# Two of seven Strassen forms rebuilt on VectorE, and exponentials moved behind the Silu

### What is the reference?

```python
xn = _layernorm(x)
# attention branch: sparse causal offsets (0..32, 48, 64, ..., 1536), 16 heads
alpha = softmax(q . k[t - offset] / 8 + pos_bias)
a = xn + (sum(alpha * v[t - offset]) * gate) @ w_out        # q, k, v, gate from the rms-normed xn
a = a + (silu(rms(a) @ w_ffn_gate) * (rms(a) @ w_ffn_up)) @ w_ffn_down
# wide branch: D = 1024, hidden = 4096
h = silu(xn @ w1.T * s1) * (xn @ w2.T * s2)
h = gelu(h @ h1.T * h1_s)                                   # 4096 x 4096
h = gelu(h @ h2.T * h2_s)                                   # 4096 x 4096
out = x + a + h @ w3.T * w3_s
```

### Which lines change?

The spill keeps five forms (B11, B21, B22, T1, T3) and `d_frm` shrinks to five. The reloads come in the order B11, T1, B22, T3, B21, each still behind the product that frees its tile. T2 = B22 - T1 and T4 = B21 - T2 are made by VectorE in five pieces of 1536 columns each; the products of step 16 wait for pieces. The second layer has its forms in other tiles: T2 in that of the old T4, T4 in that of the old B22, B22 in that of the old T2. In the steps of the first layer VectorE makes two forms of output instead of four. On ScalarE the copies of a point stay ahead of the Silu in the W steps, and the exponentials of the point go behind it.

```diff
 NEG = -1.0e30
 FORMS = ("B11", "B21", "B22", "T1", "T2", "T3", "T4")
 ORDER = ("B11", "T1", "T2", "T3", "B21", "T4", "B22")
+KEPT = ("B11", "B21", "B22", "T1", "T3")
+RELOAD = ("B11", "T1", "B22", "T3", "B21")
 T_AT = {"T1": 1, "T3": 2, "T2": 3, "T4": 4}
 QUARTER = {"A11": 0, "A12": 1, "A21": 2, "A22": 3}
 DENSE = 128
...
 
 
     st1 = ExitStack()
-    s_F = {}
-    for f in ("B11", "T1", "T2", "T3", "B21", "T4"):
-        s_F[f] = sb(st1, f"s_F{f}", [128, 16 * 512], BF16)
+    s_slot = [None] * 7
+    for k in (0, 1, 5, 3, 4, 2):
+        s_slot[k] = sb(st1, f"s_F{k}", [128, 16 * 512], BF16)
     s_blk = sb(st1, "s_blk", [128, 3 * 2048], BF16)
     s_stB = sb(st1, "s_stB", [128, 4 * 512], BF16)
     s_stA = sb(st1, "s_stA", [128, 4 * 512], BF16)
     s_tm = sb(st1, "s_tm", [128, 3 * 512], F32)
-    s_F["B22"] = sb(st1, "s_FB22", [128, 16 * 512], BF16)
+    s_slot[6] = sb(st1, "s_F6", [128, 16 * 512], BF16)
+    s_F = [dict(zip(ORDER, s_slot)), dict(zip(ORDER, [s_slot[k] for k in (0, 1, 5, 3, 4, 6, 2)]))]
     blk = [s_slab[:, i * 2048:(i + 1) * 2048] for i in range(6)] + [s_blk[:, i * 2048:(i + 1) * 2048] for i in range(3)]
     tA = {f: s_stA[:, i * 512:(i + 1) * 512] for i, f in enumerate(("G12", "B11", "B21", "B22"))}
-    tB = {f: s_stB[:, i * 512:(i + 1) * 512] for i, f in enumerate(("T1", "T2", "T3", "T4"))}
+    tB = {f: s_stB[:, i * 512:(i + 1) * 512] for i, f in enumerate(("T1", "T3"))}
     t1, t2, t3 = (s_tm[:, i * 512:(i + 1) * 512] for i in range(3))
     s_ksp = [sb(st1, f"s_ksp{i}", [128, NSP * 512], BF16) for i in range(2)]
     s_qu = [sb(st1, f"s_qu{i}", [128, 256], BF16) for i in range(2)]
...
         last = g % 32 == 15
         return 5 * g + {"P1": 1, "C11": 2, "C22": 4 if last else 3, "C21": 3 if last else 4, "C12": 5}[what]
 
+    def n_up(r, j):
+
+        return 98 * r + 4 * j
+
     def n_t(g):
 
-        return 4 * (32 * (g // 32) + 16 + g % 32)
+        return n_up(g // 32, 16) + 2 * (g % 32)
+
+    def t_made(g):
+
+        return n_t(g) + (2 if g % 32 < 15 else 4)
 
     spA, spB = {}, {}
     nA = nB = 0
...
         def product(g, bank, what, form, start=True):
             wt = blk[b_h[g, what]]
             r, i = g // 32, g % 32
-            if i == 16:
+            if i == 16 and form in KEPT:
                 t.wait_ge(q_F[form], 16 * (r + 1))
             for j in range(16):
+                if i == 16 and form not in KEPT and j < 15 and j % 3 == 0:
+                    t.wait_ge(v_r, 10 * r + (5 if form == "T4" else 0) + j // 3 + 1)
                 if i == 0 and j >= 14:
                     if form == "B11":
                         t.wait_ge(v_f, 2 * (32 * r + 2 * j) + 1)
                     elif form[0] == "B":
                         t.wait_ge(v_f, 2 * (32 * r + 2 * j + 1) + (1 if form == "B21" else 2))
                     else:
-                        t.wait_ge(v_t, 4 * (32 * r + j) + T_AT[form])
+                        t.wait_ge(v_t, n_up(r, j) + T_AT[form])
                 if i == 16 and j == 15:
                     if form[0] == "B":
                         t.wait_ge(a_h, a_out(g - 1, "C" + form[1:]))
                     else:
                         t.wait_ge(v_t, n_t(g - 1) + T_AT[form])
-                mm = t.matmul(bank, wt[:, j * 128:(j + 1) * 128], s_F[form][:, j * 512:(j + 1) * 512],
+                mm = t.matmul(bank, wt[:, j * 128:(j + 1) * 128], s_F[i // 16][form][:, j * 512:(j + 1) * 512],
                               start=(start and j == 0), stop=(j == 15), skip_group_check=not start)
             mm.then_inc(t_h, 1)
 
...
         def forms(n0, g11, g12, g21, g22, out):
             v.tensor_sub(out["T1"], g12, g11).then_inc(v_t, 1)
             v.tensor_sub(out["T3"], g22, g12).then_inc(v_t, 1)
+            if "T2" not in out:
+                return
             v.wait_ge(v_t, n0 + 1)
             v.tensor_sub(out["T2"], g22, out["T1"]).then_inc(v_t, 1)
             v.wait_ge(v_t, n0 + 3)
             v.tensor_sub(out["T4"], g21, out["T2"]).then_inc(v_t, 1)
 
-        def in_place(i):
-
-            return {f: s_F[f][:, i * 512:(i + 1) * 512] for f in FORMS}
+        def in_place(layer, i):
+
+            return {f: s_F[layer][f][:, i * 512:(i + 1) * 512] for f in FORMS}
+
+        def rebuild(r, form, less):
+            n0 = 10 * r + (5 if form == "T4" else 0)
+            of = "B21" if form == "T4" else "B22"
+            v.wait_ge(t_h, 7 * (32 * r + 15) + (7 if form == "T4" else 6))
+            v.wait_ge(q_F[of], 16 * (r + 1))
+            if less in KEPT:
+                v.wait_ge(q_F[less], 16 * (r + 1))
+            for c in range(5):
+                cs = slice(c * 1536, (c + 1) * 1536)
+                if less not in KEPT:
+                    v.wait_ge(v_r, 10 * r + c + 1)
+                v.tensor_sub(s_F[1][form][:, cs], s_F[1][of][:, cs], s_F[1][less][:, cs]).then_inc(v_r, 1)
 
         def gated(r, oc):
             v.wait_ge(t_f, tg(r, oc, 1))
             v.wait_ge(a_f, 32 * r + oc + 1)
             if r and oc == 0:
                 v.wait_ge(q_spA, spA[31])
-            F = in_place(oc // 2)
+            F = in_place(0, oc // 2)
             for b in range(2):
                 dst = F["B2" + "12"[b]] if oc & 1 else (tA["G12"] if b else F["B11"])
                 v.scalar_tensor_tensor(dst, p_f[1][:, b * 512:(b + 1) * 512], cst(C_S2 + oc),
...
 
         def forms_up(r, j):
             v.wait_ge(v_f, 2 * (32 * r + 2 * j + 1) + 2)
-            F = in_place(j)
-            forms(4 * (32 * r + j), F["B11"], tA["G12"], F["B21"], F["B22"], F)
+            F = in_place(0, j)
+            forms(n_up(r, j), F["B11"], tA["G12"], F["B21"], F["B22"], F)
 
         def forms_h(g):
             i = g % 32
...
                     v.wait_ge(q_spB, spB[g - 1])
                 forms(n_t(g), tA["B11"], tA["G12"], tA["B21"], tA["B22"], tB)
             else:
-                F = in_place(15)
+                F = in_place(1, 15)
                 forms(n_t(g), F["B11"], tA["G12"], F["B21"], F["B22"], F)
 
         def release(waits):
...
             attend(p0)
             if 0 < i <= 16:
                 forms_h(g - 1)
+            if i == 16:
+                rebuild(r, "T2", "T1")
             sum_late(g)
             attend(p0 + 1)
             v.wait_ge(t_h, 7 * g + 3)
...
             if i:
                 v.wait_ge(a_h, a_out(g - 1, "C22"))
             v.tensor_add(t3, X, t2).then_inc(v_e, 1)
+            if i == 16:
+                rebuild(r, "T4", "T2")
             attend(p0 + 3)
             if i < 31:
                 sums_early(g + 1)
...
                 a.wait_ge(t_av, u)
             a.activation(s_PT[:, :], p_PT[:, :], AF.Copy).then_inc(a_pt, 1)
 
-        def attend(point):
+        copies, exponentials = ("qkcopy", "ptcopy", "gcopy"), ("exps",)
+
+        def attend(point, kinds=copies + exponentials):
             for (what, u) in att_a.get(point, ()):
+                if what not in kinds:
+                    continue
                 if what == "qkcopy":
                     qkcopy(u)
                 elif what == "exps":
...
             if what == "C12":
                 dst = tA["G12"]
             elif i == 15:
-                dst = s_F["B" + what[1:]][:, 15 * 512:16 * 512]
+                dst = s_F[1]["B" + what[1:]][:, 15 * 512:16 * 512]
             else:
                 dst = tA["B" + what[1:]]
             a.activation(dst, src, AF.Gelu, scale=cst(col)).then_inc(a_h, 1)
...
             if i:
                 a.wait_ge(q_spA, spA[g - 1])
                 if i <= 16:
-                    a.wait_ge(v_t, n_t(g - 1) + 4)
+                    a.wait_ge(v_t, t_made(g - 1))
             elif g:
                 a.wait_ge(q_spA, spA[g - 1])
             hidden(g, "C11", pA)
...
         for s, (kind, r, i) in enumerate(STEPS):
             if kind == "W":
                 for n in range(4):
-                    attend(first_point[s] + n)
+                    attend(first_point[s] + n, copies)
                     if n % 2 == 0:
                         silu(r, 2 * i + n // 2)
+                    attend(first_point[s] + n, exponentials)
             else:
                 pair(32 * r + i, s)
         for (what, u) in after(att_a):
...
                 s.wait_ge(a_h, a_out(g, "C21"))
                 dst = d_frm[r].ap().rearrange("f p (j t) -> p f j t", j=16)
                 s.dma_start(dst[:, 0:3, i, :], s_stA[:, 512:2048].rearrange("p (f t) -> p f t", f=3)).then_inc(q_spA, 16)
-                s.wait_ge(v_t, n_t(g) + 4)
-                s.dma_start(dst[:, 3:7, i, :], s_stB[:, :].rearrange("p (f t) -> p f t", f=4)).then_inc(q_spB, 16)
+                s.wait_ge(v_t, t_made(g))
+                s.dma_start(dst[:, 3:5, i, :], s_stB[:, 0:1024].rearrange("p (f t) -> p f t", f=2)).then_inc(q_spB, 16)
             elif i > 15:
                 s.wait_ge(a_h, a_out(g, "C12"))
                 s.dma_start(d_hid[r].ap()[:, (i - 16) * 2048:(i - 15) * 2048], s_stA[:, :]).then_inc(q_spA, 16)
 
         def reload(r, k):
```

(12 more changed lines are left out.)

### Where does the old version spend its time?

The page is one execution under the profiler, slowest core; times in us unless marked ns, Lnnn a source line. Parts: engine busy times, 40 slices in busy tenths (PEclk is TensorE's granted clock), DMA queues, the critical chain, the costliest instruction groups (busy, mean ns, idle before and its releaser), DMA issues.

```text
span 3409.3 us, 45958 instructions; the slowest of 8 cores (3387.8 to 3409.3 us)
## 1 busy us (share of the span) xinstructions
PE 3211.7 (94%) x16088; PEld 1470.8 (43%) x16088; DVE 1873.4 (55%) x2420; ACT 936.9 (27%) x1656; POOL 205.9 (6%) x384
## 2 busy tenths in 40 slices
PE   5999998999997999998999999899998799999999
PEld 2444444444443444443444444344443344444444
DVE  3532377777775676757778777557764013211122
ACT  3544333322322233333333233223322001111100
POOL 0000000000000000000000000000000000000000
PEclk9999999999998999999999999999999899999999
DMA  8853355578779667675557777876677986544367
GB/s 192 205 155 111 100 115 103 110 148 164 154 159 242 151 132 149 135 155 106 107 110 151 156 160 161 213 175 141 134 147 186 209 237 184 135 76 75 71 155 176
DMA packets 244398, 506.56 MB, mean 149 GB/s; under 512 B 36160, under 2 KB 162000, under 8 KB 234320
## 3 DMA queue, kind: packets, MB, share of 16 engines
q0 software_dynamic: 54720, 234.38, 40.0%
q1 hardware_dynamic: 189456, 269.25, 25.8%
HBM read 626.48 MB, written 104.10 MB: 214 GB/s over the span
## 4 chain that ended last, share of the span: by engine, by line
PE 78%; DMA 10%; DVE 5%; issue 3%; ACT 3%; SPq 1%; DVEq 0%; another core or an unknown queue 0%; ACTq 0%; POOLq 0%
PE p_f L657 38%; PE p_f L766 19%; PE p_gm L527 9%; PE p_f L635 8%; PE p_o L711 2%; DMA s_slab<-h_in 2%; DMA s_xx<-x_in 1%; DMA s_FB<-d_frm 1%; DMA s_FT<-d_frm 1%; DMA s_R<-d_hid 1%; ACT s_P L1202 1%; DMA d_g<-s_gs 1%; DMA s_x<-x_in 1%; DVE s_FB L973 1%; PE p_PT L587 1%
## 5 line engine op out<-in xcount | busy, mean ns | idle before, releaser
L657 PE MATMUL p_f<-s_FT,s_slab 128*128 128x512 bf16 x2736 | 614.7, 381 | 18.2 <-DMA s_FT<-d_frm 16.9
L657 PE MATMUL p_f<-s_FB,s_slab 128*128 128x512 bf16 x2048 | 468.2, 383 | 14.1 <-DMA s_FB<-d_frm 14.0
L657 PEld LDWEIGHTS p_f<-s_FT,s_slab 128*128 128x128 bf16 x2736 | 265.1, 98 | 331.8 <-issue 24.4
L527 PE MATMUL p_gm<-s_wm,s_xa 128*128 128x512 bf16 x1408 | 311.7, 383 | 13.2 <-DVE s_xa L821 7.4
L657 PE MATMUL p_f<-s_FT,s_blk 128*128 128x512 bf16 x1360 | 309.3, 383 | 12.6 <-DMA s_FT<-d_frm 12.6
L766 PE MATMUL p_f<-s_xn,s_slab 128*128 128x512 bf16 x1408 | 307.2, 381 | 4.2 <-ACT s_hatt L1332 4.2
L657 PEld LDWEIGHTS p_f<-s_FB,s_slab 128*128 128x128 bf16 x2048 | 196.9, 99 | 241.7 <-issue 24.6
L635 PE MATMUL p_f<-s_blk,s_slab 128*128 128x512 bf16 x944 | 234.3, 395 | 57.4 <-ACT s_tm L1243 42.7
L766 PE MATMUL p_f<-s_R,s_slab 128*128 128x512 bf16 x1024 | 230.0, 387 | 35.5 <-DVE s_oo L1097 25.5
L657 PE MATMUL p_f<-s_FB,s_blk 128*128 128x512 bf16 x1024 | 230.4, 379 | 0.3 <-DMA s_FB<-d_frm 0.3
L527 PEld LDWEIGHTS p_gm<-s_wm,s_xa 128*128 128x128 bf16 x1408 | 138.6, 99 | 185.3 <-issue 23.3
(11 more groups left out here) (147 smaller groups left out, 3514.9 us busy)
## 6 DMA issues: line engine op xcount, KB each, us to landing
s_slab<-h_in POOLq DMA_DIRECT2D x171, 512.0 KB, 6.9
s_ksp<-d_kv SPq DMA_DIRECT2D x192, 256.0 KB, 6.0
s_blk<-h_in POOLq DMA_DIRECT2D x85, 512.0 KB, 6.8
s_slab<-w_in POOLq DMA_DIRECT2D x54, 512.0 KB, 6.0
s_slab<-wf_in POOLq DMA_DIRECT2D x22, 1024.0 KB, 7.8
d_hid<-s_stA SPq DMA_DIRECT2D x32, 512.0 KB, 3.2
s_R<-d_hid SPq DMA_DIRECT2D x8, 2048.0 KB, 28.8
s_slab<-w_in POOLq DMA_DIRECT2D x16, 1024.0 KB, 11.6
```

The source lines that it names most:

```text
L527: mm = t.matmul(p_gm[gi & 3][:, :], xa3[p][:, kc, tt * 128:(tt + 1) * 128], wm3[m][:, kc, :], start=(kc == 0), stop=(kc == 7))
L657: mm = t.matmul(bank, wt[:, j * 128:(j + 1) * 128], s_F[form][:, j * 512:(j + 1) * 512], start=(start and j == 0), stop=(j == 15), skip_gr ...
```

### How long did it take before?

| what | value |
|---|---|
| time, median of 3 | 3423.12 us |
| the profiled execution: time, span | 3410.93 us, 3409.3 us |
| PE busy | 3211.7 us (94%) |
| DVE busy | 1873.4 us (55%) |
| ACT busy | 936.9 us (27%) |
| first W steps, 450 to 652 us: PE busy, granted clock | 180.98 of 202 us, 0.96 |
| first layer boundary, 1060 to 1080 us: PE busy, granted clock, DMA | 7.34 of 20 us, 0.69, 277 GB/s |
| the same, 1080 to 1100 us | 13.73 of 20 us, 0.84, 307 GB/s |
| reloads `s_FT<-d_frm` x8, `s_FB<-d_frm` x6 | 1920 KB each, 28.2 and 38.9 us to landing |

### Faster or slower?

The kernel now needs 2.4% less time.

| what | before | after |
|---|---|---|
| time, runs compared | 3420.95 and 3423.12 us | 3339.26, 3339.58 and 3342.63 us |
| ratio | | 0.9762, 95% interval 0.9733 to 0.979 |
| profiled execution: span | 3409.3 us | 3337.7 us |
| PE busy | 3211.7 us | 3172.4 us |
| both up-projection stretches | 542.8 us | 486.6 us |

The changed kernel is faster by 2.4%.

What follows compares the result with a forecast made beforehand. TensorE was taken to bound the kernel, idle only where something arrives late. Gains of 44 us in the up-projection and 18 us for two boundaries sum to 62, so 3361 us from 3423, range 3336 to 3384.

Steps and rivals of the forecast that it cites:

- The two places: Up-projection steps, where TensorE waits 43.4 us for the Silu, and layer boundaries, with 29.5 + 14.3 us of waits for reloads.
- the main mechanism: Up-projection: on even points exponentials stand just ahead of a Silu and TensorE waits; putting them behind it gains 44 us.
- point 5: Layer boundaries: if reloads in flight share the rings, B21, still fifth to land, lands earlier, worth 3 us more per boundary.
- The chance above one half: Whole kernel: 0.62 for a time within 2%, beside 0.36 for faster by over 2% and 0.02 for slower.
- Eight softmax units meet a Silu: Up-projection: eight units on even points cause about 39 of 43.4 us of Silu waits, which go; odd ones keep 0.7 us waits.
- Each such gap costs 1.5 us more by the clock: Up-projection: after each of eight large gaps matmuls run at the lower clock, some 1.5 us each, 12 us in all.
- New waits take back 7 us: Up-projection: VectorE is well filled, so some 7 us of the gain return as new waits, leaving 44 us.
- the waits of the sixth and seventh product: Layer boundaries: these waits, 3.16 + 1.78 us, and lower-clock time, 5.00 against 3.61, surely go: 6.3 us per boundary.
- Remaking the two forms on VectorE is hidden: Layer boundaries: remaking costs VectorE 4.6 us per form, hidden because TensorE can start after the first of five pieces.
- The way to the other side: Boundaries: VectorE blocked on B22 and B21 costs 20 us each; the Silu's gap becomes one for the gated product: 3440 us.

### Why was the prediction right, and where its terms were off?

The measured cause. The kernel became 2.4% faster mainly because in the up-projection steps the exponentials of the attention no longer stand ahead of the Silu in ScalarE's queue. Before, such a Silu stood behind exponentials that waited for VectorE, and TensorE waited for the Silu: 43.4 us in all, 4.5 us after the change. With that edit alone the kernel measured 0.9819 of the time before (0.9775 to 0.9863); with the forms alone 0.994. In the trace 56 of 72 us lie in the up-projection and 16 in the boundary between the two 4096x4096 layers.

The forecast, 3361 us with a range of 3336 to 3384, held the measured 3339 to 3343 us, but only by 3 to 7 us: 62 us were foreseen and 72 found in the traces (about 81 in the timed runs). The two places and the main mechanism were right, one smaller step failed (point 5) and the sum was too small, so that the range held owes something to luck. The chance above one half was put on a change within 2%, and the ratio came out at 0.976.

1. Eight softmax units meet a Silu, and their gaps, about 39 us of the 43.4, go; the small ones stay. This held: TensorE's waits for the Silu fell to 4.5 us over 6 small gaps, and in the run with this edit alone to 4.1 us.

2. Each such gap costs 1.5 us more by the clock, 12 us in all. Too small. That was read from the first twelve matmuls after one gap (4.09 for 2.75 us), and that gap was the mildest of the eight. Over the whole stretches TensorE's busy time for the same matmuls fell by some 17 us (491.2 to 474.2 us in the kernel with only the exponentials moved, whose trace has every matmul), 2.1 us per gap and 1.3 to 2.9 in single cases, with the granted clock up from 0.96 and 0.94 to 0.99 and 0.98. After other gaps the twelve took up to 5.28 us, nearly all of them at 1.2 GHz. By the Trainium skill ("TensorE: Matmul & The Clock Gate", Wait — 56ns, not 53.3ns?) matmuls of 512 columns start 215.7 ns apart at 2.4 GHz and 426.7 ns apart at 1.2 GHz; the trace agrees: twelve in 2.75 us, the last one's 0.38 us taken off, are 215 ns apart, and the slow ones behind the gaps 426 to 427 ns.

3. New waits take back 7 us because VectorE is well filled. This was the term furthest off: nothing was given back. TensorE's waits for gated products were 8.3 us before and 7.7 us after, all but 0.6 us in one wait at the start of the second half that the change doesn't touch. The gaps and the clock gave 56.3 us where 44 were forecast.

4. At the boundary, the waits of the sixth and seventh product go, 6.3 us each time. This held: from the start of the fifth product, that of B21, to the end of the step it took 20.2 us before and 12.1 after at the first boundary, 18.5 and 12.5 us at the second, so 8.1 and 6.0 us less. Of the 8.1 us, 1.5 are B21's own product, which ran in 4.84 us for 6.30.

5. B21, the fifth form reloaded, lands 3 us earlier each time, since fewer reloads share the rings. This step failed: its product started 35.3 us into the first step of the second layer before and 33.7 after, and at the second boundary 37.8 and 37.6 us. From its issue the reload took 33.41 us before and 33.39 after, and 44.30 and 41.26 us at the second boundary, where it was issued 2.9 us later in the step. With four reloads of the same size ahead of it in both kernels, what comes behind the fifth hardly delays it. Points 4 and 5 together were 18 us forecast and 15.8 us measured.

6. Remaking the two forms on VectorE is hidden. This held: a form took 4.43 us (4.6 forecast), TensorE waited 4.7 us for pieces in all, and with no remaking at all the first steps of the second layer were as long (46.1 and 49.6 us beside 45.9 and 50.1) and the kernel no faster (one run, 3345.77 us).

7. The way to the other side, VectorE blocked at the two remakings and 20 us lost per boundary, didn't come: VectorE did wait for reloads, 11.21 us at the first remaking and 14.78 at that of the second boundary, but TensorE in that time waited for earlier reloads and ran their products, and then stood 0.96 and 3.7 us for the first piece.

What bounds the boundary still: with each reload cut to 8 of 15 blocks the first steps of the second layer fell to 31.5 and 31.8 us and the kernel to 3311.83 us (one run). The bytes that must come back set most of it, and VectorE does not. Whether the reloads would gain by an earlier issue was not tried.

### What carries over to other kernels?

In an in-order queue shared by a side task and the main path, look for the side task's instruction that itself waits for another engine and stands just ahead of a main-path one; the queued operation inherits that wait. Price a gap on TensorE by the busy time of the whole stretch and not by the first matmuls behind one gap: here the slow matmuls added some four tenths of the gaps again (17.0 us on 40.6). Before such a split, compare the counts of matmul records: with 50 of them missing, it came out as 19.7 us on 36.5. Where a stage waits for bytes, making part of them anew on a half-idle engine shortens it only behind the last reload that still must land.

### What did the runs show of the hardware?

In every trace the reloads of 1920 KB landed in their order of issue. Taking away the two behind the fifth brought the fifth's product only 1.6 and 0.2 us forward. Over the first step of the second layer the DMA engines are busy 0.97 to 1.00 of the time at 283 to 293 GB/s; with two reloads fewer it is 0.89 to 0.93 at 249 to 260 GB/s, as the last one has landed some 13 us before the step ends. A busy share near 1 doesn't fix the rate: in the changed kernel from 1021 to 1034 us, with transfers of the attention just issued, it was 0.96 to 1.02 at 145 to 165 GB/s. The Trainium skill ("DMA: Bandwidth & Descriptors", the table of specifications at its head) states a limit of about 358 GB/s per core for HBM; no window read here reached it, the highest being 319 GB/s.
